# Six windowed-attention layers: the token shift by DMA, the residual in place, the feed forward unrolled, and the layers joined without barriers

## The chip, the cores and the metric

The kernel runs on one core of a Trainium2 chip. TensorE (PE) multiplies matrices, VectorE (DVE), ScalarE (ACT) and GpSimd (POOL) do the elementwise work, and SyncE (SP) issues most DMAs. Every engine has its own program; they meet through semaphores alone. The metric is the time of one execution in device microseconds (us), lower being better.

## The reference

A model on x of 4 sequences of 1024 tokens with 128 channels: a windowed attention, a feed forward and a top-k attention, each with a residual and a layer norm, and then the part that the change is about, six layers (`DEPTH = 6`):

```python
for i in range(DEPTH):
    x = attn_layer(shift_tokens(x), Wqkv[i], q_scale[i], k_scale[i], Wo[i]) + x
    x = ffn_layer(shift_tokens(x), ln_g[i], ln_b[i], W1[i], b1[i], W2[i], b2[i]) + x
```

`shift_tokens` keeps channels 0 to 63 of a token and takes channels 64 to 127 from the token before it in its sequence (zeros for the first). `attn_layer` projects to queries, keys and values of 16 heads of 64, scales queries and keys to unit norm, rotates them by position, lets each window of 32 tokens see itself and the window before it, and projects 1024 columns back to 128. `ffn_layer` is a layer norm, a product with W1 to 2 x 341 columns, `a * gelu(gate)`, and a product with W2. A last layer norm is taken of the six layers' output plus their input.

## The kernel before

X holds the 4096 tokens in SBUF, as 32 tiles of 128 tokens (`T = 32`), a token on each partition. Two buffers hold the shifted input with channels on partitions: XS for an attention, XT for a feed forward. Three stages come first (attention, feed forward, top-k attention), then the six layers in a hardware loop over the layers, on each engine in its own function: `deep_sync`, `deep_pool`, `deep_tensor`, `deep_scalar`, `deep_vector`.

The attention of a layer is a pipeline over the tiles (`rounds`, L807), written out tile by tile. Round k takes the scores of tile k, the values and output of tile k-1, queries and values of tile k+1, keys of tile k+2. On PE a round is: scores of the first eight heads (a mask product L1079, 32 small products L1082), a projection (L1016), scores of the other eight, a projection, values (L1116), transposed keys (L1054), transposed probabilities (L1094), output projection (L1126), projections, the transposed new x (`turn_x`, L1134), transposed queries (L1062), transposed probabilities of the second half, a projection. ACT takes the exponentials (L1262, eight instructions for each half of the heads) and copies results out of PSUM: squares L1225, the output `keep_out` L1287, keys L1245 and L1246, queries L1252, probabilities `keep_p` L1274, values L1237, and the new x into XT shifted by a column (`keep_x`, L1280 and L1281). DVE takes the row maxima (L1384), multiplies them into a bias (L1394), inverts the sums (L1412), normalises (L1405), does rotations and norms, and adds the residual into a buffer of its own (L1421), from where POOL copies it into X (L956). POOL also does the powers (L929, L937) and two additions (L943, L949). SP moves the values of each tile into window order, ten DMAs for a tile (`windows` and `next_window`), which the values product of PE waits for.

The feed forward takes eight groups of 512 tokens (`walk_groups`, L815), four of them in a hardware loop: PE turns a group of XT back to tokens on partitions (`group_turn`, L1159), DVE takes its mean and variance and centres it, PE turns it again (`group_back`, L1164), ACT scales it with the layer norm's factors into XT, PE multiplies with W1 (three chunks of gate L1190 and `a` L1191), ACT takes the gelu (L1321), DVE the gated product (L1472), PE multiplies with W2 (L1205), DVE adds the residual (L1478) into a buffer, POOL copies it into X (L980), and PE and ACT turn it into XS (L1171, L1312 and L1313). The order on each engine is the order of the code; no scheduler changes it. `layer_barrier` (L799) holds all five engines at the start of each attention and of each feed forward.

## Time and profile before

| what | us |
|---|---|
| three runs | 4901.12, 4904.38, 4913.83 (median 4904.38) |
| the profiled execution | 4900.16 |
| its span, first to last instruction | 4898.40 |
| PE busy | 4382.4 (89% of the span) |
| ACT busy | 3403.0 (69%) |
| DVE busy | 3355.5 (69%) |
| POOL busy | 2242.2 (46%) |
| mean granted TensorE clock | 0.956 of full speed |

All rows are from the profiled execution, in us from the start of its span. An engine's busy share is a mean over stages that differ; the rows below are therefore taken stage by stage: the rounds of the six attentions, the stretch from the last scores of a layer to the first scores of the next, and the stretch behind the last scores of the last layer.

### The profile page before, as it was taken

To read this page: it belongs to the slowest core of one execution; us is meant where nothing else is said; L and a number is where in the kernel's file an instruction comes from. 1 tells how busy PE (TensorE), PEld (TensorE's weight loads), DVE (VectorE), ACT (ScalarE), POOL (GpSimd) and SP (SyncE) were. 2 spreads that over 40 slices of the span, in tenths; PEclk is the share of its full clock that TensorE was granted. 3 is DMA by queue.
4 is the path that set the end of the run, shared out by engine and by line. 5 is a ranking of instruction groups with operands and counts; after the bars stand their busy time and mean duration, and the time that the engine had idled before them with its cause. 6 is when DMAs were issued, how large, how long until landed. Compare 5 with 4: busy or idle time off the path is not lost.

```text
span 4898.4 us, 169315 instructions
## 1 busy us (share of the span) xinstructions
PE 4382.4 (89%) x68987; PEld 3042.4 (62%) x68987; DVE 3355.5 (69%) x6986; ACT 3403.0 (69%) x9956; POOL 2242.2 (46%) x1185
## 2 busy tenths in 40 slices
PE   6999987759999799998899988999889998899986
PEld 4888864436666566665566665666656666566664
DVE  5777776567777477774677756777557775577765
ACT  4666642338888388884688856888658886488872
POOL 0000000026666266662566635666346664366652
PEclk9999988879999899999999998999989999999998
DMA  1000000012222022221222211222112222022221
GB/s 55 1 2 2 1 19 0 0 30 65 69 70 68 29 62 70 64 71 36 59 69 65 72 45 50 67 68 71 54 34 70 71 65 70 23 71 66 69 66 49
DMA packets 167610, 243.73 MB, mean 50 GB/s; under 512 B 41180, under 2 KB 65440, under 8 KB 165664
## 3 DMA queue, kind: packets, MB, share of 16 engines
q1 hardware_dynamic: 166816, 232.71, 17.9%
q8 instruction: 551, 9.03, 0.8%
q14 instruction: 243, 1.99, 0.1%
HBM read 27.06 MB, written 4.19 MB: 6 GB/s over the span
## 4 chain that ended last, share of the span: by engine, by line
PE 42%; ACT 24%; issue 12%; DVE 3%; POOL 2%; ACTq 0%; DVEq 0%; DMA 0%; POOLq 0%; SPq 0%
PE ps L1016 13%; ACT arena L1262 11%; PE ps L1116 8%; PE ps L1082 8%; ACT arena L1246 4%; ACT arena L1225 3%; ACT arena L1287 3%; PE ps L1205 3%; PE ps L1190 3%; PE ps L1191 3%; PE ps L1079 2%; ACT arena L1274 1%; PE ps L1054 1%; PE ps L1126 1%; ACT XT L1281 1%
## 5 line engine op out<-in xcount | busy, mean ns | idle before, releaser
L1262 ACT ACTIVATE arena<-ps,arena 128x64 f32<-128x64 f32 x3072 | 1197.3, 418 | 256.1 <-DVE arena L1394 256.0
L1016 PE MATMUL ps<-Wqkv,XS 128*128 128x512 f32 x2304 | 1222.2, 633 | 70.0 <-ACT XT L1281 36.3
L949 POOL TENSOR_TENSOR arena<-arena 128x1024 f32<-128x1024 f32 x192 | 452.1, 2355 | 882.9 <-DVE arena L1357 882.9
L1262 ACT ACTIVATION_READ_ACCUMULATOR arena<-ps,arena 128x1 f32 x3072 | 673.3, 219 | 0.0
L937 POOL TENSOR_TENSOR arena<-arena,half 128x16 f32<-128x16 f32 x192 | 563.0, 2932 | 126.4 <-ACT arena L1262 112.4
L929 POOL TENSOR_TENSOR arena<-arena,half 128x16 f32<-128x16 f32 x192 | 556.7, 2899 | 75.5 <-DVE arena L1368 75.5
L1016 PEld LDWEIGHTS ps<-Wqkv,XS 128*128 128x128 f32 x2304 | 375.5, 195 | 289.2 <-issue 219.9
L1116 PEld LDWEIGHTS ps<-arena 64*64 64x64 f32 x24576 | 392.4, 136 | 212.4 <-issue 211.9
L1365 DVE TENSOR_REDUCE floored<-arena 128x16 f32<-128x1024 f32 x384 | 466.7, 1215 | 78.1 <-ACT arena L1225 77.8
L1116 PE MATMUL ps<-arena 64*64 64x32 f32 x24576 | 422.2, 221 | 73.7 <-issue 68.4
L1082 PEld LDWEIGHTS ps<-arena 64*32 64x32 f32 x24576 | 364.8, 107 | 181.2 <-issue 180.1
L1357 DVE TENSOR_TENSOR arena<-ps,rope_l 128x1024 f32<-128x1024 f32 x384 | 465.4, 1212 | 0.0
L1225 ACT ACTIVATE arena<-ps 128x1024 f32<-128x1024 f32 x384 | 405.2, 1055 | 74.4 <-PE ps L1016 74.3
L943 POOL TENSOR_TENSOR arena<-arena 128x1024 f32<-128x1024 f32 x192 | 452.3, 2356 | 0.0
L1384 DVE TENSOR_REDUCE arena<-ps 128x8 f32<-128x512 f32 x384 | 263.0, 685 | 273.0 <-PE ps L1082 271.0
L1082 PE MATMUL ps<-arena 64*32 64x64 f32 x24576 | 433.8, 218 | 9.3 <-issue 8.4
L1126 PE MATMUL ps<-Wo,arena 128*128 128x128 f32 x3072 | 388.9, 281 | 6.6 <-ACT arena L1287 6.6
L201 POOL TENSOR_TENSOR rstd<-ve,half 128x4 f32<-128x4 f32 x32 | 34.1, 1065 | 782.9 <-DVE ve L179 782.9
L1126 PEld LDWEIGHTS ps<-Wo,arena 128*128 128x128 f32 x3072 | 371.9, 198 | 7.3 <-ACT arena L1287 7.3
L408 ACT ACTIVATE arena<-arena 128x256 f32<-128x256 f32 x512 | 253.3, 498 | 125.5 <-DVE arena L451 125.5
L1376 DVE TENSOR_TENSOR arena<-arena 128x1024 f32<-128x1024 f32 x192 | 235.0, 1224 | 130.4 <-POOL arena L943 129.9
L1287 ACT COPY arena<-ps 128x1024 f32<-128x1024 f32 x192 | 195.3, 1017 | 142.3 <-PE ps L1116 132.1
(182 smaller groups left out, 7943.0 us busy)
## 6 DMA issues: line engine op xcount, KB each, us to landing
arena<-arena SPq DMA_DIRECT2D x1152, 128.0 KB
arena<-arena SPq DMA_DIRECT2D x768, 64.0 KB, 2.1
Wqkv<-in_L_ffn_Wqkv SPq DMA_DIRECT2D x7, 1536.0 KB, 6.6
Wo<-in_L_ffn_Wo SPq DMA_DIRECT2D x7, 512.0 KB, 7.4
X<-in_L_attn_x SPq DMA_DIRECT2D x4, 512.0 KB, 6.1
out_x<-X SPq DMA_DIRECT2D x8, 256.0 KB, 2.3
out_x<-arena SPq DMA_DIRECT2D x8, 256.0 KB, 2.2
W<-in_L_ffn_W SPq DMA_DIRECT2D x6, 341.0 KB
```

What stands on the lines that cost most here:

```text
L929: nc.gpsimd.tensor_tensor(out=D_rn[:, 1, :], in0=D_ssq[:, 1, :], in1=half[:, 0:HEADS], op=ALU.pow).then_inc(d_rn_k, 1)
L937: nc.gpsimd.tensor_tensor(out=D_rn[:, 0, :], in0=D_ssq[:, 0, :], in1=half[:, 0:HEADS], op=ALU.pow).then_inc(d_rn_q, 1)
L943: nc.gpsimd.tensor_tensor(out=D_t1[:, 1, :], in0=D_t1[:, 1, :], in1=D_t2[:, 1, :], op=ALU.add).then_inc(d_k_add, 1)
L949: nc.gpsimd.tensor_tensor(out=D_qk[:, 0, :], in0=D_t1[:, 0, :], in1=D_t2[:, 0, :], op=ALU.add).then_inc(d_q, 1)
L1016: return nc.tensor.matmul(ps[:, 2 * j + c, :], XS[:, n * P:n * P + P], Wqkv[:, at], start=True, stop=True)
L1082: ins = nc.tensor.matmul(ps[WIN * w:WIN * w + WIN, 6 + e, 64 * c:64 * c + 64], D_qT[at, c, WIN * w:WIN * w + WIN], D_kT[at, n % 2, c, WIN ...
L1116: ins = nc.tensor.matmul(ps[64 * e:64 * e + 64, 4 + g, P * j + WIN * w:P * j + WIN * w + WIN], D_vw[key, n % 2, w, d:d + DH], D_pT[key, e, ...
L1126: ins = nc.tensor.matmul(ps[:, 4, 0:P], D_oT[:, c % 2, c // 2, :], Wo[:, c, :], start=(c == 0), stop=(c == PAIRS - 1))
L1225: nc.scalar.activation(D_sq[:, j, :], banks(2 * j, 2), ACT.Square).then_inc(done, 1)
L1262: ins = nc.scalar.activation(D_p[:, 64 * at:64 * at + 64], ps[:, 6 + e, 64 * c:64 * c + 64], ACT.Exp, bias=D_bias[:, at:at + 1], scale=D_r ...
L1357: nc.vector.tensor_tensor(t1, q, cos.to_broadcast([P, HEADS, DH]), ALU.mult).then_inc(done, 1)
L1365: nc.vector.tensor_reduce(floored[:, j, :, 0], D_sq[:, j, :].rearrange(heads, h=HEADS), AX_X, ALU.add).then_inc(d_sum_k if j else d_sum_q, 1)
```

## The change

The feed forward's shifted input is no longer made by PE and ACT (`turn_x`, `keep_x`, the transposed `group_turn`). It is copied by SP with tokens on partitions, from X into `XM`, which lies in the space of XT: three DMAs for four tiles (`move`), the second of them over 127 partitions, in pieces of 64 numbers. DVE reads XM from SBUF. The residuals are added in X itself, so that POOL's two copies go. The eight groups are written out, with two sets of gate buffers (`E_h`, gated in place) and no inner loop. There are no barriers between the layers. The last tile of an attention and the first two groups of its feed forward are written in one order, and so are the last two groups and the first projections of the next layer; the same start of a layer (`next_layer(-1)` and its like) stands ahead of the loop, and the last layer makes one too, which nothing reads. The weights come by three semaphores instead of two. The copy of the six layers' input that the last norm adds is loaded by ACT at the end of the loop, into XM, instead of by SP. The last norm is written out.

```diff
-ARENA = 23552
+ARENA = 23680
...
+        E_own = carve(5 * GTOK)
+        E_h = [[E_own[:, c * GTOK:(c + 1) * GTOK] for c in range(3)],
+               [D_p[:, 0:GTOK], D_p[:, GTOK:2 * GTOK], E_own[:, 3 * GTOK:4 * GTOK]]]
+        E_xnT = [E_own[:, 4 * GTOK:5 * GTOK], D_pT_flat[:, 0:GTOK]]
+        XM = XT[:, 0:COLS].rearrange("p (t d) -> p t d", t=T)
...
-        def layer_barrier(eng, l, half_of):
-            barrier(eng, 5 * (BEFORE + half_of) + 10 * l)
-            apart(eng)
...
+            def move(l, g):
+
+                sp.wait_ge(d_x1, T * l + GT * (g + 1))
+                apart(sp)
+                if g >= 2:
+                    sp.wait_ge(d_moved[g % 2], 24 * NG * l + 48 * (g // 2))
+                    apart(sp)
+                tiles = slice(GT * g, GT * g + GT)
+                last = GT - g % 2
+                load(XM[:, tiles, 0:64], X[:, tiles, 0:64], d_moved[g % 2])
+                load(XM[1:P, tiles, 64:P], X[0:P - 1, tiles, 64:P], d_moved[g % 2])
+                load(XM[0:1, GT * g + 1:GT * g + 1 + last, 64:P], X[P - 1:P, GT * g:GT * g + last, 64:P], d_moved[g % 2])
...
-                sp.wait_ge(s_wload, 64 * l + 64)
-                apart(sp)
-                layer_barrier(sp, l, 1)
...
+                    next_window(l, k)
+                    if k + 1 < T:
+                        windows(l, k + 1)
+                    if k and k % GT == 0:
+                        move(l, k // GT - 1)
...
+                move(l, NG - 1)
+                sp.wait_ge(d_y, T * l + T)
+                apart(sp)
+                load_output(bass.ds((l + 1) % DEPTH, 1))
+                windows(l, T)
+                sp.wait_ge(e_y, NG * l + NG)
+                apart(sp)
...
-                def turn_x(n):
-                    if not inside(n):
-                        return
-                    pe.wait_ge(d_x1, T * l + n + 1)
-                    apart(pe)
-                    nc.tensor.transpose(ps[:, 5, 0:P], D_x1[:, n % 2, :], ident[:, :]).then_inc(d_xT_ps, 1)
...
-                    project_keys(k + 2, 0)
-                    turn_x(k - 1)
-                    project_keys(k + 2, 1)
-                    project_values(k + 1, 0)
...
+                for g in range(NG - 2):
+                    hidden(l, g + 1, 0)
+                    if g:
+                        group_x(l, g - 1)
+                    hidden(l, g + 1, 1)
+                    group_back(l, g + 2)
+                    hidden(l, g + 1, 2)
+                    group_y(l, g)
...
-                def keep_x(n):
-                    if not inside(n):
-                        return
-                    act.wait_ge(d_xT_ps, T * l + n + 1)
-                    nc.scalar.copy(XT[0:64, n * P:n * P + P], ps[0:64, 5, 0:P])
...
+            act.wait_ge(e_xn, NG * DEPTH)
+            act.wait_ge(s_x0, 16 * NG)
+            for b in range(B):
+                act.dma_start(XM[:, TB * b:TB * b + TB, :], out_v[:, TB * b:TB * b + TB, :]).then_inc(s_x0, 16)
+            act.wait_ge(s_x0, 16 * NG + 16 * B)
+            barrier(act)
...
-                    nc.vector.tensor_tensor(D_x1[:, None, n % 2, :], X[:, n:n + 1, :], ps[:, None, 4, 0:P], ALU.add).then_inc(d_x1, 1)
...
+                x = X[:, n:n + 1, :]
+                nc.vector.tensor_tensor(x, x, ps[:, None, 4, 0:P], ALU.add).then_inc(d_x1, 1)
...
+            def statistics(l, g):
+                u = g % 2
+                r = Steps(dve, e_chain)
+                r.turn(NG * l + g, 2 * GT)
+                dve.wait_ge(d_moved[u], 24 * NG * l + 48 * (g // 2 + 1))
+                if g:
+                    dve.wait_ge(d_moved[1 - u], 24 * NG * l + 48 * ((g - 1) // 2 + 1))
+                apart(dve)
+                for j in range(GT):
+                    r.add(nc.vector.bn_stats(st[:, u, j, :], XM[:, GT * g + j, :]))
+                r.wait()
...
```

In a round of PE, from the first transposed probabilities to the last projection, before (`ps` is PSUM, `Wo` and `Wqkv` the weights, XS the shifted input):

```order
L1091 REGISTER_ALU
L1094 MATMUL ps<-ident,arena 128x128 x4
L1126 MATMUL ps<-Wo,arena 128x128 x8
L1016 MATMUL ps<-Wqkv,XS 128x512
L1134 MATMUL ps<-ident,arena 128x128
L1016 MATMUL ps<-Wqkv,XS 128x512 x2
L1062 MATMUL ps<-ident,arena 128x128 x8
L1091 REGISTER_ALU
L1094 MATMUL ps<-ident,arena 128x128 x4
L1016 MATMUL ps<-Wqkv,XS 128x512
```

The same place after:

```order
L1065 REGISTER_ALU
L1068 MATMUL ps<-ident,arena 128x128 x4
L1096 ISA
L1098 MATMUL ps<-Wo,arena 128x128 x8
L994 MATMUL ps<-Wqkv,XS 128x512 x3
L1038 MATMUL ps<-ident,arena 128x128 x8
L1065 REGISTER_ALU
L1068 MATMUL ps<-ident,arena 128x128 x4
L994 MATMUL ps<-Wqkv,XS 128x512
```

`turn_x` (L1134) is gone from between the projections, and with it the place where PE waited for `keep_x` before the last one.

SP in a round that ends a group of four tiles, before (`arena` holds the values and their windows):

```order
L830 DMA arena<-arena 32x512
L830 DMA arena<-arena 64x512 x3
L830 DMA arena<-arena 32x512
L830 DMA arena<-arena 64x512 x3
L830 DMA arena<-arena 32x512 x2
L861 REGISTER_ALU
```

And after:

```order
L816 DMA arena<-arena 32x512
L816 DMA arena<-arena 64x512 x3
L816 DMA arena<-arena 32x512
L816 DMA arena<-arena 64x512 x3
L816 DMA XT<-X 128x4x64
L816 DMA XT<-X 127x4x64
L816 DMA XT<-X 1x3x64
L816 DMA arena<-arena 32x512 x2
L846 REGISTER_ALU
```

The three DMAs of a move (`XT<-X`) stand behind the windows of the next tile and ahead of the two pieces that `next_window` loads for the tile after.

PE at the last tile of a layer, before (`xn` holds a centred group):

```order
L1126 MATMUL ps<-Wo,arena 128x128 x8
L1134 MATMUL ps<-ident,arena 128x128
L1091 REGISTER_ALU
L1094 MATMUL ps<-ident,arena 128x128 x4
L1105 REGISTER_ALU
L1116 MATMUL ps<-arena 64x32 x64
L1126 MATMUL ps<-Wo,arena 128x128 x8
L1134 MATMUL ps<-ident,arena 128x128
L137 REGISTER_ALU
L1159 MATMUL ps<-ident,XT 128x128 x4
L1179 ISA
L1164 MATMUL ps<-ident,xn 128x128 x4
```

PE at the same place after:

```order
L1088 MATMUL ps<-arena 64x32 x64
L1104 MATMUL ps<-ident,xn 128x128 x4
L1065 REGISTER_ALU
L1068 MATMUL ps<-ident,arena 128x128 x4
L1098 MATMUL ps<-Wo,arena 128x128 x8
L1113 ISA
L1116 MATMUL ps<-arena,W 128x512
L1117 MATMUL ps<-arena,W 128x512
L1065 REGISTER_ALU
L1068 MATMUL ps<-ident,arena 128x128 x4
L1116 MATMUL ps<-arena,W 128x512
L1117 MATMUL ps<-arena,W 128x512
```

The first transposes and products of the feed forward (L1104, L1116, L1117) have moved in between the parts of the last tile, the barrier (L137) and the transposes of XT are gone.

PE at the end of a layer, before:

```order
L1188 REGISTER_ALU
L1190 MATMUL ps<-XT,W 85x512
L1191 MATMUL ps<-XT,W 85x512
L1171 MATMUL ps<-ident,arena 128x128 x4
L1201 REGISTER_ALU
L1205 MATMUL ps<-W,arena 128x128 x12
L1171 MATMUL ps<-ident,arena 128x128 x4
L1010 REGISTER_ALU
L1010 COMPARE_AND_BRANCH
```

And after:

```order
L1120 REGISTER_ALU
L1126 MATMUL ps<-W,arena 128x128 x12
L804 REGISTER_ALU
L994 MATMUL ps<-Wqkv,XS 128x512 x2
L1131 REGISTER_ALU
L1134 MATMUL ps<-ident,X 128x128 x4
L1030 REGISTER_ALU
L1032 MATMUL ps<-ident,arena 128x128 x8
L994 MATMUL ps<-Wqkv,XS 128x512 x2
L1038 MATMUL ps<-ident,arena 128x128 x8
L1147 REGISTER_ALU
L1147 COMPARE_AND_BRANCH
```

The queries', values' and next keys' projections (L994) and the turned keys and queries (L1032, L1038) of the next layer stand among and behind the last W2 products (L1126) and ahead of the branch; before, they stood behind the branch and a barrier.

## Rows read from the trace of the kernel before

**Rows 1.** Windows: sums of 186 rounds, of five layer joins, and the tail

```profile
sum 2985.86, PE 2827.66 PEld 1944.39 DVE 2240.58 ACT 2563.76 POOL 1983.24; mean PE 471.28 PEld 324.07 DVE 373.43 ACT 427.29 POOL 330.54
...
sum 671.86, PE 539.64 PEld 353.66 DVE 298.63 ACT 250.84 POOL 171.90; mean PE 107.93 PEld 70.73 DVE 59.73 ACT 50.17 POOL 34.38
...
4750.29:4898.40 148.11, 93.99 (x813) 64.46 (x811) 73.96 (x260) 44.51 (x91) 30.79 (x39) 0.79 0.16 51
```

**Rows 2.** Timeline of PE over one round: start, busy us, instructions

```profile
2015.25 0.39 PE L1079 MATMUL ps<-mask_win,identb 128*128 128x512 bf16 x1
...
2018.89 1.12 PE L1016 MATMUL ps<-Wqkv,XS 128*128 128x512 f32 x2
2019.95 2.07 PE L1116 MATMUL ps<-arena 64*64 64x32 f32 x128
2021.95 1.09 PE L1054 MATMUL ps<-ident,arena 128*128 128x128 f32 x8
2022.88 0.60 PE L1094 MATMUL ps<-ident,arena 128*128 128x128 f32 x4
2023.31 1.95 PE L1126 MATMUL ps<-Wo,arena 128*128 128x128 f32 x16
...
2025.96 0.27 PE L1134 MATMUL ps<-ident,arena 128*128 128x128 f32 x1
2026.07 1.88 PE L1016 MATMUL ps<-Wqkv,XS 128*128 128x512 f32 x4
...
2028.66 0.60 PE L1094 MATMUL ps<-ident,arena 128*128 128x128 f32 x4
2029.49 1.10 PE L1016 MATMUL ps<-Wqkv,XS 128*128 128x512 f32 x2 [0.23 <-ACT XT L1281]
2030.57 0.39 PE L1079 MATMUL ps<-mask_win,identb 128*128 128x512 bf16 x1
```

**Rows 3.** Timelines of DVE and ACT over the same round

```profile
2017.58 0.17 DVE L1394 TENSOR_TENSOR arena<-arena 128x8 f32<-128x8 f32 x1
2017.87 0.40 ACT L1262 ACTIVATE arena<-ps,arena 128x64 f32<-128x64 f32 x1 [1.33 <-DVE arena L1394]
...
2022.08 1.02 ACT L1287 COPY arena<-ps 128x1024 f32<-128x1024 f32 x1
...
2027.59 0.20 DVE L1412 RECIPROCAL arena<-arena 128x8 f32<-128x8 f32 x1 [0.65 <-ACT arena L1262]
```

**Rows 4.** Timeline of PE in the round before: a stop

```profile
2006.14 0.55 PE L1116 MATMUL ps<-arena 64*64 64x32 f32 x23 [0.54 <-issue]
```

**Rows 5.** Timeline of PE over one group of a feed forward

```profile
1626.64 1.03 PE L1190 MATMUL ps<-XT,W 128*128 x2
...
1631.80 0.60 PE L1159 MATMUL ps<-ident,arena 128*128 128x128 f32 x4
1632.23 0.60 PE L1171 MATMUL ps<-ident,arena 128*128 128x128 f32 x4
...
1633.11 2.84 PE L1205 MATMUL ps<-W,arena 128*128 128x128 f32 x24
1635.79 1.02 PE L1190 MATMUL ps<-XT,W 128*128 x2
```

**Rows 6.** Chain of waits where a layer ends

```profile
1693.36 2.75 issue
```

**Rows 7.** DVE's timeline where the last norm begins

```profile
4858.69 0.69 DVE L1490 TENSOR_TENSOR arena<-X,arena 128x512 f32 x1 [0.88 <-DVEq L136]
```

**Rows 8.** The page: packets, MB, share of 16 engines; DMA issues, KB, us to landing

```profile
q1 hardware_dynamic: 166816, 232.71, 17.9%
...
out_x<-X SPq DMA_DIRECT2D x8, 256.0 KB, 2.3
...
arena<-out_x SPq DMA_DIRECT2D x1, 0.5 KB, 8.7
```

**Rows 9.** DMA queues from 1066.7 to 1069.1, where one store of X lands

```profile
q1 hardware_dynamic: 528, 0.26, 38.6%
```

More of the change, by code:

```diff
@@ L1007, in deep_tensor @@
+            barrier(pool)
+            for g in range(NG):
+                pool.wait_ge(o_z, g + 1)
+                nc.gpsimd.tensor_tensor(out=rstd[:, g % 2, :], in0=ve[:, g % 2, :], in1=half[:, 0:GT], op=ALU.pow).then_inc(o_rstd, 1)
         def deep_tensor(pe):
```

1099 lines of the change are left out of this document (554 added, 545 removed).

## The prediction

> **What bounds the kernel now.** I read the table of stages first, by windows over PE, then the timelines of PE, ACT and DVE inside one stage, then the chain of waits where a layer ends, then the DMA rows.
>
> By windows the span of 4898.40 us falls into four parts [rows 1]: 186 steady rounds, 31 in each of six attentions, from the first scores of a tile to the first scores of the next (2985.86, 16.05 each); five joins, from the last tile's scores to the next layer's first scores (671.86, 134.4 each); the tail behind the last layer's last scores (148.11); and what is left, 1092.57 ahead of the first scores. The change touches the first three, and next to nothing of the fourth.
>
> In a steady round PE is busy for 15.20 of 16.05 us (2827.66 / 186, [rows 1]), so PE looks like the bound. The timelines say something finer. A round without a disturbance takes 15.32 us (2015.25 to 2030.57, [rows 2]), and in it two engines wait for each other [rows 3]: ACT waits 1.33 us for DVE's bias of 2017.58 and starts at 2017.87; DVE waits 0.65 us for ACT's exponentials before it inverts at 2027.59. From the end of the bias (2017.75) to that inverse lie 9.84 us of ACT, and the remaining 5.48 of the 15.32 are DVE's way from an inverse to the next bias. This ring closes without PE, but for one place: ACT's copy of the output (L1287) starts at 2022.08, just when PE's values end (2019.95 + 2.07 = 2022.02), and so stands for about 0.1. The ring alone would take 15.22. The mean of 16.05 comes from every second round, in which PE stops in the middle of a product and waits for nothing the profile shows (0.54 us, [rows 4]); with short rounds of 15.32 the others must take 2 x 16.05 - 15.32 = 16.78. In these PE is the bound.
>
> In a join PE is busy for only 107.9 of 134.4 us [rows 1]: 26.5 us idle. A part of them is the loop's end, a gap of 2.75 us that the chain has as "issue" [rows 6]; the others are barriers and the cold start and end of two pipelines.
>
> **The change part by part.**
>
> *Rounds: turn_x and keep_x leave.* PE's transposed x costs 0.11 us (2025.96 to 2026.07, [rows 2]). Its copy by ACT is what PE's last projection waits for: from turned probabilities to that projection are 0.83 us (2028.66 to 2029.49), where the same transposes elsewhere are followed after 0.43 (2022.88 to 2023.31): 0.40 more. With some 0.1 for the refill behind a wait, PE's round falls by 0.62 to 14.7. A short round then hits the ring: 15.32 to 15.22, 0.10 less. A long round gains the 0.62, and as PE now has 0.5 us of slack against the ring, a part of a stop (I take a quarter of the slack, 0.14) also disappears in it: 0.76. The mean is 0.43, over rounds 1 to 30 of six layers (round 0 has no transposed x): 180 x 0.43 = 77 us. Bounds: nothing, if longer stops eat it; all rounds at the ring's 15.22, 186 x 0.83 = 154. I take 77, the only one that uses both kinds of round as they are. POOL's copies and DVE's target change nothing here: neither engine is waited for at these places.
>
> *Rounds: the moves come.* Seven of a layer's eight are issued in a round, behind the windows of the next tile. Their pieces are 256 bytes; the trace has no such transfer. Of the 512-byte pieces of X's stores, 528 packets took 38.6% of 16 engines over 2.4 us, 28 ns each [rows 9]; the mean packet of the big queue took 84 ns (0.179 x 16 x 4898.4 / 166816, [rows 8]). How the 508 pieces of the second copy are spread over the DMA engines no row shows. Spread over 16 they land in the 2.3 us of the stores [rows 8]; on a single engine they take 14.2 us at 28 ns, 42.7 at 84. What stands behind a move on SP are the two pieces that `next_window` loads; PE wants them in its values 2 rounds and 4.7 us later (2019.95 - 2015.25), so 2 x 16.05 + 4.7 = 36.8 us, and 34.5 if they land in 2.3. At 28 ns, the row that is nearest in size and kind, everything is hidden: I take 0, and 42.7 as the upper end (rival four).
> On this the Trainium skill, in "DMA: Bandwidth & Descriptors", section "Why a DMA increments its semaphore by 16 and not by 1", states that a DMA from SP uses the largest number of engines up to 16 that divides its slowest dimension, which makes one engine of 127 partitions. No row here shows it; by that rule the single-engine numbers of the sentences before hold, and by an even spread the 2.3 us.
>
> *Joins.* I build the new join from PE's work, as rows have it. The last tile's attention: two times scores (3.64 less the projection of 0.86 between them: 2.8), two times values (2.0) and output (1.8 to 1.95), two times turned probabilities (0.43) [rows 2]: 11.3. Eight groups: W1 5.16 (1626.64 to 1631.80), two transposes of 0.44, W2 2.68 (1633.11 to 1635.79) [rows 5]; the third transposes, L1159, go: 8.72 each, 69.7. The next layer's first queries, values and two tiles of keys: eight projections of 0.92 (1.88 for two, [rows 2]) and two turns of 0.93 (2021.95 to 2022.88): 9.2. Together 90.2 of work.
> Waits: at the head, the last tile's second probabilities come after the ring's 12.3 us (2015.25 to 2027.59) plus about a microsecond of inverse, normalising and hand-over, and PE has by then done 10.0 (both scores, one values, one output, a centred group, half of the probabilities, W1's first chunk): some 3.4, and smaller ones of 0.4. At the end PE waits for the keys' copies between turned keys and the next keys' projection (a copy of 128 x 1024 takes 1.02, [rows 3], and stands behind the turn's end and a smaller copy: 2.35), and for the queries' copy before the first scores (1.45). Sum 7.6. The loop's end takes 2.75 on each engine [rows 6], 1.45 of it beside that last wait: 1.3. Four stops like that of [rows 4]: 2.2. The new join is 90.2 + 7.6 + 1.3 + 2.2 = 101.3, 33.1 less than 134.4; five joins give 165. Bounds: PE's work alone, 44 a join, 221; and a join in which the ends overlap half as well (rival two).
> The statistics read XM from SBUF. The last move is issued when the last tile's residual is done; its group is due on DVE only four groups later (4 x 8.7), and even 14.2 us are covered by that.
>
> *Tail and start.* Before, the last norm begins at 4858.69 [rows 7], 108.4 after the last scores, and takes 39.7 to the end of the span. Now the last layer makes a next layer's front as well, and ACT issues the load of the input behind its last copy, some 98.5 after the scores (101.3 without the branch and the last wait); the load lands 8.7 later [rows 8], uncovered, then the norm: 98.5 + 8.7 + 39.7 = 146.9, against 148.1: 1 us. Bounds: a quicker load 7, a later one -9. At the start POOL no longer waits for the stores of X (2.3, [rows 8]) before the first layer: 2.
>
> *Sum.* 77 + 165 + 1 + 2 = 245. The profiled span becomes 4653, its execution with the 1.8 around it (4900.16 - 4898.40) 4655. That execution is 4.2 under the median of the runs: **4660 us**.
>
> **The rivals.**
>
> One: the rounds give nothing. PE's stops come from its stream of instructions, as they come in the middle of a product with nothing awaited [rows 4]; if they are a rate that PE can't outrun, a shorter round only makes them longer. Against it speaks that every second round has none. 4660 + 77 = 4737.
>
> Two: the ends overlap badly. The engines run their code in the written order, and a gelu that stands behind an exponential, or a product behind turned probabilities, is held by it. If the third transposes go (8 x 0.44 = 3.5) and half of the 26.5 idle us [rows 1], a join takes 118: 16.7 x 5 = 83 more than forecast, 4743. For it: the last tile's ring has no next tile to cover it. Against: 8 groups of PE's work stand ready.
>
> Three: the stops vanish in PE's new slack, and every round runs at the ring's 15.22: 154 instead of 77, 4583. For it: the slack of 0.5 is about a stop's 0.54. Against: a stop hits PE where the ring waits for it, too.
>
> Four, slower than before: the second copy of a move is one engine's work at the mean packet's 84 ns. It takes 42.7 us against the 34.5 that its followers on SP may have; 8.2 us late, 42 times, 344: about 5004. From 68 ns a piece it begins to cost, from 34.5 + 245/42 = 40.3 us, 79 ns a piece, the kernel is slower than before. Against it: the 84 are a mean over mostly larger packets, and the small ones took 28 [rows 8, 9].
> The one-engine rule of "DMA: Bandwidth & Descriptors" in the Trainium skill is what this rival needs, but by itself it costs nothing: the price of a piece decides.
>
> **How the numbers follow.** Forecast 0.52, rival one 0.15, two 0.10, three 0.13, four 0.08; 0.02 for a result near no change. Faster by over 0.3% (about what a measurement of this kernel can tell from no change) are the forecast and rivals one to three: 0.90; slower 0.09, same 0.01. The range goes from 4580, just under rival three, to 4760, over rivals one and two, and leaves out rival four and a join at its work alone together with short rounds.
>
> **What would show it.** By the same windows: rounds with a mean near 15.6, short ones near 15.2, no wait for ACT ahead of PE's last projection; if rounds stay at 16.05, rival one, if all are 15.2, rival three. Joins near 101 with PE busy for about 90; 118 with waits of PE for ACT or DVE inside the feed forward is rival two. Waits of ACT's values copy or of PE's values for a DMA, in the rounds behind every fourth, are rival four. The prediction is wrong if the sum of the joins falls by less than 80, or a round that carries a move is longer than its neighbours by over 1 us.

## The result, and the profile after

The changed kernel takes 4704.25 us (median of four runs, 4696.04 to 4711.24); on the same chip the kernel before took 4909.1 (4901.12 to 4923.74). The ratio is 0.9579, with a 95% interval of 0.9550 to 0.9608: 205 us saved, where 245 were forecast. On the median of 4904.38 that the prediction started from the ratio makes 4698; forecast were 4660, in a range that reached to 4760.

The windows of the profile after, cut at the same places as [rows 1]: first the sum over the 186 rounds, then the first of the five joins and their sum, then the tail. Columns: length, busy time (and instructions) of PE, PE's weight loads, DVE, ACT, POOL, granted clock, DMA share, GB/s.

```profile
sum 2927.18, PE 2791.24 PEld 1931.43 DVE 2249.95 ACT 2463.93 POOL 1945.32; mean PE 15.01 PEld 10.38 DVE 12.10 ACT 13.25 POOL 10.46
...
1579.56:1683.91 104.35, 94.39 (x811) 60.98 (x811) 58.83 (x153) 49.81 (x94) 24.84 (x20) 0.97 0.17 49
...
sum 526.56, PE 477.02 PEld 310.74 DVE 292.83 ACT 248.47 POOL 123.23; mean PE 95.41 PEld 62.15 DVE 58.57 ACT 49.69 POOL 24.65
...
4548.31:4703.07 154.76, 96.08 (x811) 63.29 (x809) 85.88 (x266) 49.82 (x94) 35.35 (x28) 0.82 0.21 60
```

| stretch | before | after | saved | forecast |
|---|---|---|---|---|
| start, to the first scores | 1092.57 | 1094.57 | -2.0 | 2 |
| 186 rounds | 2985.86 | 2927.18 | 58.7 | 77 |
| five joins | 671.86 | 526.56 | 145.3 | 165 |
| tail | 148.11 | 154.76 | -6.7 | 1 |
| span | 4898.40 | 4703.07 | 195.3 | 245 |

A join is 105.3 us (526.56 / 5), and PE is busy in it for 95.4: 9.9 idle, where it was 26.5 [rows 1]. A round is 15.74. These are single profiled executions: five of the kernels below leave the rounds as they are after the change, or all but (the copy on POOL, the two ends taken apart, the barrier, the last layer written out), and their 186 rounds sum to 2909 to 2927. A difference of less than 20 us between the rounds of two profiles therefore shows nothing by itself, and what the rounds gained is 59 us against this profile, 59 to 77 against all six. The start was 1086 to 1096 in all these profiles, so its 2 us are nothing either.

**A short round.** PE, DVE and POOL in one undisturbed round after the change (timelines, three engines):

```profile
1354.22 1.09 PE L1032 MATMUL ps<-ident,arena 128*128 128x128 f32 x8 [0.22 <-DVE arena L1379]
...
1360.86 0.66 PE L1068 MATMUL ps<-ident,arena 128*128 128x128 f32 x4
1361.35 1.02 PE L994 MATMUL ps<-Wqkv,XS 128*128 128x512 f32 x2
```

```profile
1350.56 2.35 POOL L943 TENSOR_TENSOR arena<-arena 128x1024 f32<-128x1024 f32 x1
1357.41 2.36 POOL L947 TENSOR_TENSOR arena<-arena 128x1024 f32<-128x1024 f32 x1 [4.50 <-DVE arena L1364]
1359.91 2.91 POOL L939 TENSOR_TENSOR arena<-arena,half 128x16 f32<-128x16 f32 x1
1362.79 2.90 POOL L934 TENSOR_TENSOR arena<-arena,half 128x16 f32<-128x16 f32 x1
1365.66 2.36 POOL L943 TENSOR_TENSOR arena<-arena 128x1024 f32<-128x1024 f32 x1
```

```profile
1352.94 1.23 DVE L1379 TENSOR_TENSOR arena<-arena 128x1024 f32<-128x1024 f32 x1 [1.24 <-POOL arena L943]
...
1356.12 1.21 DVE L1364 TENSOR_TENSOR arena<-ps,rope_l 128x1024 f32<-128x1024 f32 x1
```

From one keys' addition on POOL (L943) to the next are 15.10 us, and hardly anything in between is free (0.14 us ahead of L939 is the largest gap): POOL's addition ends, DVE scales the keys at once (L1379), and works on to the rotated queries (L1364, ending 1357.33); POOL adds them (L947), takes two powers (L939, L934) and adds the next keys. POOL's four instructions are 10.6 us, DVE's way is 4.5. PE stands at the turned keys for 0.22 us, behind L1379. The place where PE waited for `keep_x` [rows 2] has become a step of 0.49 (1360.86 to 1361.35) without a wait.

**The groups of the page** for PE over the whole span (busy, mean ns | idle before, releaser):

```profile
L994 PE MATMUL ps<-Wqkv,XS 128*128 128x512 f32 x2320 | 1188.4, 622 | 15.2 <-ACT arena L1234 10.8
L1088 PE MATMUL ps<-arena 64*64 64x32 f32 x24576 | 417.2, 221 | 65.3 <-issue 65.1
...
L1032 PE MATMUL ps<-ident,arena 128*128 128x128 f32 x1544 | 218.9, 285 | 66.3 <-DVE arena L1379 55.1
```

Of the projections, the page before has:

```profile
L1016 PE MATMUL ps<-Wqkv,XS 128*128 128x512 f32 x2304 | 1222.2, 633 | 70.0 <-ACT XT L1281 36.3
```

The 36.3 us behind ACT's L1281, all in the rounds, are gone. The 55.1 us of waiting for the scaled keys are no news over the whole span: before, the turned keys (L1054) waited 53.1 us for DVE. But then 10 of these lay in the rounds, the rest in the joins and ahead of the loop; now 35 lie in the rounds. The stops in the values product are about as they were (65 us; [rows 4] shows one from before). Below, stops are PE's gaps of over 0.15 us in the rounds that wait for nothing, summed: 71 us here, 85 before.

**Rounds with and without a stop.** Leaving out the first round of each layer, 180 rounds are left. Before, 92 of them have a stop, most of them every second round, and take 16.61 us in the mean; the 88 without take 15.35. After, 63 have a stop, at no fixed distance, and take 16.58; the 117 without take 15.13. So rounds with a stop are as long as they were, and there are fewer of them; in the five kernels named above 61 to 65 have one.

Eight rounds of this profile take 17.9 to 18.9 us. One of them, with its stop and its window (the column after POOL is the granted clock):

```profile
2129.52 0.30 PE L1088 MATMUL ps<-arena 64*64 64x32 f32 x2 [1.63 <-issue]
2121.13:2139.40 18.27, 16.64 (x311) 12.20 (x311) 12.31 (x21) 13.63 (x42) 10.89 (x5) 0.91 0.23 60
```

From 2130.3 to 2133.7 the granted clock is 0.50, the lower level of 1.2 GHz, and the turned probabilities and the output's sixteen products take 1.06 and 2.82 us, where 0.60 and 1.95 are usual. In all eight PE had stopped for 1.2 to 1.7 us just before. The profile before has three such rounds, those of the kernels below none to eight; they make much of the spread between profiles.

### The profile page after: what moved, and what is told of

Its sections match the earlier page's. It is cut to its first block, busy times and chain, and to the rows that moved or that the text cites. A ratio compares the mean times of both kernels' runs of the same rounds, so it can differ in the third digit from the quotient of the medians.

```text
span 4703.1 us, 166550 instructions
## 1 busy us (share of the span) xinstructions
PE 4284.0 (91%) x68635; PEld 2985.0 (63%) x68635; DVE 3373.1 (72%) x6994; ACT 3307.2 (70%) x9579; POOL 2160.3 (46%) x914
## 4 chain that ended last, share of the span: by engine, by line
PE 33%; POOL 25%; DVE 12%; issue 10%; ACT 1%; POOLq 0%; DMA 0%; ACTq 0%; DVEq 0%
POOL arena L939 8%; POOL arena L934 8%; PE ps L994 8%; POOL arena L943 6%; PE ps L1098 5%; PE ps L1088 3%; POOL arena L947 3%; DVE arena L1379 3%; PE ps L1032 3%; PE ps L1058 3%; PE ps L1126 2%; PE ps L1116 2%; PE ps L1117 2%; DVE arena L1364 2%; PE ps L1068 2%
## 5 line engine op out<-in xcount | busy, mean ns | idle before, releaser
L994 PE MATMUL ps<-Wqkv,XS 128*128 128x512 f32 x2320 | 1188.4, 622 | 15.2 <-ACT arena L1234 10.8
L947 POOL TENSOR_TENSOR arena<-arena 128x1024 f32<-128x1024 f32 x193 | 454.6, 2356 | 880.7 <-DVE arena L1364 880.7
L939 POOL TENSOR_TENSOR arena<-arena,half 128x16 f32<-128x16 f32 x193 | 567.9, 2942 | 139.1 <-ACT arena L1246 91.0
L934 POOL TENSOR_TENSOR arena<-arena,half 128x16 f32<-128x16 f32 x194 | 563.0, 2902 | 31.7 <-DVE arena L1373 31.7
L994 PEld LDWEIGHTS ps<-Wqkv,XS 128*128 128x128 f32 x2320 | 386.9, 193 | 250.5 <-issue 200.5
L943 POOL TENSOR_TENSOR arena<-arena 128x1024 f32<-128x1024 f32 x193 | 454.3, 2354 | 96.8 <-DVE arena L1364 96.8
L1364 DVE TENSOR_TENSOR arena<-ps,rope_l 128x1024 f32<-128x1024 f32 x387 | 469.3, 1213 | 0.0
L1379 DVE TENSOR_TENSOR arena<-arena 128x1024 f32<-128x1024 f32 x193 | 249.1, 1291 | 205.6 <-POOL arena L943 202.6
L1032 PE MATMUL ps<-ident,arena 128*128 128x128 f32 x1544 | 218.9, 285 | 66.3 <-DVE arena L1379 55.1
```

The lines of the kernel that those rows point to most:

```text
L934: nc.gpsimd.tensor_tensor(out=D_rn[:, 1, :], in0=D_ssq[:, 1, :], in1=half[:, 0:HEADS], op=ALU.pow).then_inc(d_rn_k, 1)
L939: nc.gpsimd.tensor_tensor(out=D_rn[:, 0, :], in0=D_ssq[:, 0, :], in1=half[:, 0:HEADS], op=ALU.pow).then_inc(d_rn_q, 1)
L943: nc.gpsimd.tensor_tensor(out=D_t1[:, 1, :], in0=D_t1[:, 1, :], in1=D_t2[:, 1, :], op=ALU.add).then_inc(d_k_add, 1)
L947: nc.gpsimd.tensor_tensor(out=D_qk[:, 0, :], in0=D_t1[:, 0, :], in1=D_t2[:, 0, :], op=ALU.add).then_inc(d_q, 1)
L994: return nc.tensor.matmul(ps[:, 2 * j + c, :], XS[:, t * P:t * P + P], Wqkv[:, at], start=True, stop=True)
L1364: nc.vector.tensor_tensor(t1, q, cos.to_broadcast([P, HEADS, DH]), ALU.mult).then_inc(done, 1)
```

## The experiments

Twelve runs, in three sets, each set on one chip with the kernel before beside it. Ratios are to the kernel before of the same set, so that they can be held against 0.9579. "Rounds" is the sum of the 186 rounds in the run's profile.

**POOL's copy back in.**

```diff
                     add_queries(l, k + 1)
+                    if k:
+                        pool.wait_ge(d_x1, T * l + k)
+                        apart(pool)
+                        nc.gpsimd.tensor_copy(D_again[:, None, :], X[:, k - 1:k, :])
                     norm_queries(l, k + 1)
```

> The changed kernel, and on GpSimd in each round a copy of the new x (128x128) into a buffer that nothing reads, between the queries' addition and the queries' power, where the kernel before had its copy. Theory A (a short round of 15.11 us is the ring of GpSimd's two additions and two powers, 10.6 us, and of VectorE's way from the scaled keys to the rotated queries, 4.5 us): the copy and its hand-overs (0.3 to 0.4) lengthen the short rounds to 15.3 to 15.5, the 186 rounds by 25 to 50 us, the time to 4730 to 4755. Theory B (the forecast's: the short round is the ring of ScalarE and VectorE, GpSimd is not waited for): short rounds stay at 15.1, the time within 8 us of the changed kernel's 4704.

Measured: ratio 0.9575 (0.9532 to 0.9619), rounds 2927.1, short rounds 15.15 instead of 15.11. The time is theory B's; theory A's price is refuted. It does not yet say where the ring closes: L939 waits for ACT's exponentials as well (the gap of 0.14 us ahead of it), so that a copy of 0.29 us could vanish there but for 0.05 us a round; the run with the keys' addition on DVE decides. The copy that the change removed was worth nothing, as forecast.

**turn_x and keep_x back in.**

```diff
+                elif 2 <= n < T:
+                    pe.wait_ge(d_xT, NX * l + n - 1)
+                    apart(pe)
                 ins = project(2, c, n)
...
                     if k + 2 < T:
                         project_keys(l, k + 2, 0)
+                    if k:
+                        pe.wait_ge(d_x1, T * l + k)
+                        apart(pe)
+                        nc.tensor.transpose(ps[:, 5, 0:P], X[:, k - 1, :], ident[:, :]).then_inc(d_xT_ps, 1)
...
                     keep_p(l, k, 0)
+                    if k:
+                        act.wait_ge(d_xT_ps, NX * l + k)
+                        nc.scalar.copy(D_xT[0:64, 0:P], ps[0:64, 5, 0:P])
+                        nc.scalar.copy(D_xT[64:128, 1:P + 1], ps[64:128, 5, 0:P]).then_inc(d_xT, 1)
```

> The changed kernel, and in each round again the transposed new x on TensorE and ScalarE's two shifted copies of it (into a buffer that nothing reads), with the last projection waiting for them as before. Theory B (the forecast's: turn_x and keep_x are all that the rounds gave): the rounds' sum goes back by about 59 us, short rounds to 15.3 or more, the time to about 4763. Theory A: TensorE has 0.2 us of wait for the keys in a short round, which takes up a part; short rounds grow by 0.2 to 0.4, long ones by 0.2 to 0.6, the sum by 30 to 60, and with the copy's run the two don't add up to more than 59 by much: only one of them can set a round.

Measured: ratio 0.9738 (0.9715 to 0.9762). The windows over its rounds, and the line of its page for the projections:

```profile
sum 2986.32, PE 2832.12 PEld 1948.67 DVE 2251.67 ACT 2564.16 POOL 1945.48; mean PE 15.23 PEld 10.48 DVE 12.11 ACT 13.79 POOL 10.46
```

```profile
L997 PE MATMUL ps<-Wqkv,XS 128*128 128x512 f32 x2320 | 1220.6, 628 | 50.5 <-ACT arena L1311 38.3
```

The rounds are back at 2986.3, where they were before the change (2985.86, [rows 1]), short rounds at 15.34, and PE waits 38.3 us for the copies again. So the transposed x and the wait for its copies account for what the rounds gave: 59 us by these two profiles, 59 to 77 by the spread. The mix is not quite that of before: 75 rounds have a stop and take 16.85, 105 take 15.32. The joins grew too, by 15 us, although the edit does nothing in them: the stops in the last two values products of a layer went from 6.7 to 13.9 us in sum. So PE's stops move when instructions are added ahead of them.

**The keys' addition on DVE.**

```diff
-                    add_keys(l, k + 1)
                     add_queries(l, k + 1)
...
                     bias(l, k, 0)
+                    dve.wait_ge(d_rot_k, T * l + k + 2)
+                    nc.vector.tensor_tensor(D_t1[:, 1, :], D_t1[:, 1, :], D_t2[:, 1, :], ALU.add).then_inc(d_k_add, 1)
                     row_max(l, k, 1)
```

> The changed kernel with the addition of the keys' two rotated halves (128x1024) moved from GpSimd (2.36 us) to VectorE (about 1.2), between the first bias and the second row maximum of a round, where VectorE waits for TensorE's scores. Theory A: the ring through GpSimd loses 2.36 us and gains 1.2 at most, so the short rounds fall to what TensorE needs, 14.7, and the rounds' sum by 30 to 70 us: 4635 to 4675. Theory B: GpSimd is not in the ring, VectorE is; its longer way from an inverse to a bias makes the rounds the same to 0.6 us longer: 4700 to 4810.

Measured: ratio 0.9544 (0.9520 to 0.9567), rounds 2896.9, short rounds around 15.0. POOL in one round, and PE:

```profile
1344.69 2.36 POOL L947 TENSOR_TENSOR arena<-arena 128x1024 f32<-128x1024 f32 x1 [6.43 <-DVE arena L1363]
1347.52 2.91 POOL L939 TENSOR_TENSOR arena<-arena,half 128x16 f32<-128x16 f32 x1 [0.47 <-ACT arena L1245]
1350.40 2.90 POOL L934 TENSOR_TENSOR arena<-arena,half 128x16 f32<-128x16 f32 x1
1359.72 2.36 POOL L947 TENSOR_TENSOR arena<-arena 128x1024 f32<-128x1024 f32 x1 [6.42 <-DVE arena L1363]
```

```profile
1341.61 1.09 PE L1031 MATMUL ps<-ident,arena 128*128 128x128 f32 x8
...
1356.64 0.55 PE L1031 MATMUL ps<-ident,arena 128*128 128x128 f32 x3
```

POOL is free for 6.4 us, the turned keys stand behind nothing (their wait for the scaled keys in the rounds fell from 35 to 11 us), and a round is 15.03 (1341.61 to 1356.64). The ring was there and is gone, but under it lies PE, busy for all of the 15.03 and not for 14.7. So theory A has the ring and theory B falls, but the price is 0.08 us a short round. That is some 10 us in all, not 30 to 70. The 30 us that this profile's rounds lie under those of the changed kernel's are mostly something else: the first rounds of the layers are 8.5 shorter in sum, and the rest is within the spread (the sum is 8 us below the lowest with the ring, 2905). The intervals of the two ratios overlap, so the times show no gain by themselves.

**Without the moves** (the feed forward takes whatever its buffer holds).

```diff
-                    if k and k % GT == 0:
-                        move(l, k // GT - 1)
...
-                move(l, NG - 1)
...
-                dve.wait_ge(d_moved[u], 24 * NG * l + 48 * (g // 2 + 1))
```

> The changed kernel without the moves and the waits for them: the feed forward then takes what lies in its buffer instead of the shifted x. Forecast: a move costs nothing, as all of it is hidden: 4704, within 8 us, rounds with a move as long as others. Rival: the 508 pieces that go one after another (about 14 ns each in the trace, 7 us) hold up the windows or TensorE's instruction blocks: the rounds' sum falls by 10 to 30 us, and the mean stop of TensorE (0.86 us) towards the 0.73 of the kernel before.

Measured: ratio 0.9557 (0.9537 to 0.9577), rounds 2910.7. That is inside the spread of the rounds of single profiles, so the forecast's nothing stands, and a price of a few us can't be told from it. In the changed kernel a round with a move takes 15.75 us in the mean, the rounds on either side of it 15.62 and 15.49; without the moves the same rounds take 15.62, 15.56 and 15.48. What a move does on the queues can be seen in the trace of the changed kernel, in a stretch where only its second copy runs (DMA queues: packets, MB, share of 16 engines), and in SP's timeline:

```profile
q1 hardware_dynamic: 336, 0.09, 7.7%
```

```profile
1182.14 8.78 SPq L816 DMA_DIRECT2D XT<-X  x3
1191.02 2.04 SPq L816 DMA_DIRECT2D arena<-arena  x2
```

The stretch is 5.0 us (1185.3 to 1190.3): 336 packets in it are one each 14.9 ns, and 7.7% of 16 engines is the work of 1.2 engines, 18 ns a packet. The first copy of the same move, over 128 partitions, has its 512 pieces through in 0.75 us (1184.1 to 1184.85), with 16 engines busy for 78%. So the 508 pieces do go one after another, in about 7.6 us, and hold up the two pieces of `next_window` for about that long; 34.5 were free. The trace doesn't name the engines.
As far as it goes, that agrees with the rule of the Trainium skill, "DMA: Bandwidth & Descriptors", section "Why a DMA increments its semaphore by 16 and not by 1", by which 127 partitions go to a single engine.

**The move's copy split.**

```diff
-                load(XM[1:P, tiles, 64:P], X[0:P - 1, tiles, 64:P], d_moved[g % 2])
+                load(XM[1:113, tiles, 64:P], X[0:112, tiles, 64:P], d_moved[g % 2])
+                load(XM[113:P, tiles, 64:P], X[112:P - 1, tiles, 64:P], d_moved[g % 2])
```

> The changed kernel with the copy over 127 partitions split into one over 112 and one over 15. Theory C (the run without moves was 16 us shorter in the rounds because 508 pieces one after another stand in the way of TensorE's instruction blocks): the pieces spread out, TensorE's stops in the rounds fall from 71 us towards the 58 of the run without moves, the rounds' sum by 8 to 17 us. Rival: the price is that of SP's further DMAs, or a spread of single runs: stops and rounds within 5 us of the changed kernel, or up by some us for the fourth DMA.

Measured: ratio 0.9562 (0.9538 to 0.9586), rounds 2905.8, stops in the rounds 62 us. SP issues the four DMAs of the first move in 4.7 us here, where the three took 8.78. The rounds are 3 us below the spread of the five kernels above, and the stops of those are 64 to 71 us, without moves 58. `best_a` below has the split beside the keys on DVE, and there it shows nothing: rounds 2900.2 and stops 74.5 us, against 2896.9 and 73.5 with the keys on DVE alone. So theory C isn't shown, and what it could be worth is less than the spread.

**The last tile apart from the first group.** The orders of PE, ACT and DVE put all of the last tile ahead of `group_back(l, 0)`; on PE:

```diff
-                group_back(l, 0)
                 turn_p(l, T - 1, 0)
                 project_out(l, T - 2)
+                turn_p(l, T - 1, 1)
+                values(l, T - 1)
+                project_out(l, T - 1)
+                group_back(l, 0)
                 hidden(l, 0, 0)
-                turn_p(l, T - 1, 1)
                 hidden(l, 0, 1)
-                values(l, T - 1)
                 hidden(l, 0, 2)
-                project_out(l, T - 1)
                 group_back(l, 1)
```

> The changed kernel with the last tile of a layer finished on TensorE, ScalarE and VectorE before the first group of the feed forward begins: one of its two mixed ends undone. From the durations in its trace the first group's products would start some 25 us after the last scores and the second group's at 31 instead of 21.8: joins of 113 to 116 instead of 105.3, 40 to 55 us over five joins and about 9 more in the tail, 4745 to 4770. Rival: the barriers' and the branch's time was the gain, not the mixing: joins within 3 us of 105.3.

Measured: ratio 0.9723 (0.9694 to 0.9753), joins 117.7 (sum 588.3), tail 167.9. PE at that place:

```profile
1598.79 3.78 PE L1098 MATMUL ps<-Wo,arena 128*128 128x128 f32 x16 [1.11 <-ACT arena L1260]
1606.71 1.11 PE L1104 MATMUL ps<-ident,xn 128*128 128x128 f32 x4 [4.15 <-DVE xn L1435]
1608.86 2.07 PE L1116 MATMUL ps<-arena,W 128*128 128x512 f32 x2 [1.03 <-ACT arena L1266]
```

The first W1 product starts 27.7 us after the last scores (at 1581.15) instead of 9.5. Mixing the head gives 12.4 us a join and 13 in the tail. It is somewhat more than the waits: behind two of them PE runs at a granted clock of 0.50 to 0.51 (1598.7 to 1602.6 and 1608.8 to 1611.0), two W1 products take 2.07 and the output's sixteen 3.78 instead of 1.02 and 1.95.

**The next layer's projections behind the feed forward.**

```diff
-                project_keys(l, T, 0)
-                project_keys(l, T, 1)
                 hidden(l, NG - 1, 0)
...
                 group_x(l, NG - 1)
+                project_keys(l, T, 0)
+                project_keys(l, T, 1)
```

(and the queries', the values' and what follows them on ACT and DVE.)

> The changed kernel with the next layer's projections, and what follows them on ScalarE and VectorE, behind the whole feed forward: the other mixed end undone. The way from the keys' projection over squares, rotation, norm, power and scaling to the turned keys is some 11 us, of which now all but 2 lie beside the last two groups; without, some 4 us more a join: joins of 108 to 111, 15 to 28 us over five, and as much more in the tail as a join. Rival: TensorE's work there is late anyway, no more than 1 us a join.

Measured: ratio 0.9689 (0.9667 to 0.9710), joins 114.8 (sum 573.9), tail 160.7. PE waits for the scaled keys with nothing left to do:

```profile
1661.04 5.32 PE L994 MATMUL ps<-Wqkv,XS 128*128 128x512 f32 x12
1675.17 1.97 PE L1032 MATMUL ps<-ident,arena 128*128 128x128 f32 x8 [8.82 <-DVE arena L1379]
```

9.5 us a join, about twice what was expected. 8.8 us of the way through squares, rotation, norm and power are open here, where 1.8 were, and behind them the turned keys run at a granted clock of 0.50 (1.97 us instead of 1.09).

**One barrier a layer.**

```diff
                 turn_queries(l, T)
+                barrier(pe, 5 * (BEFORE + 1) + 5 * l)
```

(on all five engines at the end of the loop's body.)

> The changed kernel with one barrier of all five engines at the end of each layer's loop body. TensorE now begins the first scores beside GpSimd's last power (2.9 us, ends 2.5 us after the first scores begin) and its branch beside ScalarE's copy; a barrier puts both on the path: 4 to 7 us a join, 20 to 35 over five, and some of it back in the first round, which waits for that power anyway. Rival: the first round waits for the same things, so joins grow and the first rounds of a layer shrink by the same: a sum of joins and first rounds within 5 us.

Measured: ratio 0.9631 (0.9605 to 0.9658), joins 111.7 (sum 558.4), 6.4 more each; the first rounds of layers two to six take 16.5 to 17.7 us instead of 18.6 to 18.9, together 9 less. So of a barrier's 32 us in the joins 23 are left: part of what the joins gained is given back by the first rounds. That these wait there for GpSimd's last power was expected and is argued; the run shows only that they are shorter behind a barrier.

**The last layer written out, without the next layer's front.**

```diff
-            with pe.Fori(0, DEPTH) as l:
+            with pe.Fori(0, DEPTH - 1) as l:
+                layer(l)
+            layer(DEPTH - 1, True)
...
+                if not last:
+                    project_keys(l, T, 0)
```

(so on every engine; the load of the input goes to SP, behind the last centred group.)

> The changed kernel with the last layer written out by itself, without the next layer's projections, norms, keys and loads that nothing reads, and with the input of the six layers loaded by SyncE as soon as the last group is centred. Theory: the tail was 6.7 us longer than before because the last norm stands behind that front (105 us after the last scores) and a load (10.7 us); without both it begins some 90 us after the last scores, the tail falls from 152 to 155 us to 126 to 134, the time by 18 to 28 us. Rival: the load's landing or TensorE's last products set the norm's start anyway: tail within 8 us of 153.

Measured: ratio 0.9498 (0.9483 to 0.9514), tail 127.7. In the changed kernel the last norm starts 115.9 us after the last scores (4664.23 against 4548.31), here 89.1 (4616.28 against 4527.18). ACT's load and DVE's first sum of the changed kernel, then DVE's first sum here:

```profile
4653.53 4.69 ACTq L1336 DMA_DIRECT2D XT<-out_x  x4
```

```profile
4664.23 0.69 DVE L1527 TENSOR_TENSOR arena<-X,XT 128x512 f32<-128x512 f32 x1 [7.38 <-ACTq L136]
```

```profile
4616.28 0.69 DVE L1572 TENSOR_TENSOR arena<-X,XT 128x512 f32<-128x512 f32 x1 [1.99 <-ACTq L136]
```

The theory holds: 27 us of the tail were the front that nothing reads and the load behind it. The ratio fell by more, 40 us; what is beyond the tail lies in the rounds and the start of this profile, within their spread.

**The values product in two halves.**

```diff
+                    if k:
+                        values(l, k - 1, (0, 1))
                     project_queries(l, k + 1, 1)
                     if k:
-                        values(l, k - 1)
+                        values(l, k - 1, (2, 3))
```

> The changed kernel with TensorE's values product cut in two, the second half behind the projection of the next queries that stood ahead of both. Theory E: the stops come where TensorE runs through many short instructions in a row (scores, then values, some 500 in 6 us); a projection in between gives the next instructions time, the stops in the rounds fall from 58 to 71 us in sum to under 45, the rounds' sum by 10 to 30 us. Rival: the sum of the stops depends on the number of instructions alone: 58 to 71 again, rounds as before or longer by what the queries' squares come later.

Measured: ratio 0.9534 (0.9517 to 0.9551), rounds 2905.3, stops in the rounds 51.4 us (0.61 a stop, where it was 0.86). The stops are as many as they were and shorter, though not as far as expected, and none is followed by a drop of the clock. The rounds are 22 us under the changed kernel's, but only 4 under the lowest of the spread, so what this gives in time isn't shown; that the ring through POOL takes up a part of it would fit and isn't shown either.

The traces do show where the stops lie. Counting all instructions of PE (products, weight loads and its sequencer's) from the first scores of a layer, every one of the 83 stops of the changed kernel's rounds, and of the 116 before, is within two instructions of a place that returns every 256. Of the 444 such places in the changed kernel's rounds, 160 end a block of 256 that went by in under 4 us: 65 of them have a stop, of 1.02 us in the mean. Of the other 284, 18 have one, of 0.28. That is theory E's picture, though not all of it (with the product cut, 216 blocks take under 4 us and end in 73 stops, of 0.66), and it says why added instructions move the stops.

**All together.** `best_a` has the keys' addition on DVE, the split move and the last layer written out:

> Keys' addition on VectorE, split moves and the written-out last layer together: the gains add up if they lie in different stretches, 15 to 30 us in the rounds and 18 to 28 in the tail: 35 to 55 us under the changed kernel, a ratio to before of 0.946 to 0.951. Rival: in the rounds nothing is gained beyond the spread of profiles, then 18 to 28 and 0.952 to 0.954.

Measured: 4634.89, ratio 0.9434 (0.9418 to 0.9450); rounds 2900.2, stops 74.5, tail 127.7. `best_b` has the cut values product as well:

> The kernel of the run before, and the cut values product as well. By theory E another 10 to 30 us, a ratio to before of 0.941 to 0.949; by its rival no difference from the run before, within 6 us, or longer.

Measured: 4623.91, ratio 0.9420 (0.9405 to 0.9436), rounds:

```profile
sum 2882.00, PE 2805.20 PEld 1947.38 DVE 2454.18 ACT 2457.57 POOL 1512.40; mean PE 15.08 PEld 10.47 DVE 13.19 ACT 13.21 POOL 8.13
```

The rounds fall by 18 us against `best_a`, with stops of 45.3 instead of 74.5 us, and with one round instead of eight in which the clock falls behind a stop. That cutting the product shows more without the ring is not shown: with the ring it was 22 us between single profiles. By the times alone the two are not told apart. Both beat the changed kernel (0.9579) and the one before.

## Why the prediction came out as it did

*Rounds, 77 forecast, 58.7 measured (59 to 77 by the spread): the right cause, the wrong way through it.* That the transposed x and the wait for its copies are what the rounds give, and POOL's copy nothing, held: put back, they cost 59 us, and the copy none. The step that failed is "A long round gains the 0.62", with its 0.14 on top. The rounds with a stop, which are the long ones, took 16.61 before and 16.58 after: they gained 0.03 and not 0.76. What came instead is that 29 rounds of 180 no longer have a stop. As a sum: 88 rounds without a stop fell by 0.22 each (19 us, where 9 were forecast), 63 with one by 0.03 (2 us), 29 lost theirs and with it 1.48 each (43 us), and the first rounds took 5.5 back; that is 58.7. The forecast had 68 for the long rounds, 45 came, and by another way; that the sum is as near as it is, is luck. Why the stops are fewer is open: blocks of 256 instructions that go by in under 4 us are as many as before (162 and 160), but 93 of them ended in a stop then and 65 now.

"PE's round falls by 0.62 to 14.7" was also too much. Of the 0.40 in one step, 0.23 was a wait [rows 2], and no row or run shows the 0.1 of refill. The transposes' 0.11 and that wait make 0.34, and 15.32 less 0.34 is 14.98, near the 15.03 of the run with the keys on DVE, where PE has nothing to wait for.

Of the rivals, one (the rounds give nothing) is refuted, though its premise, that the stops come from PE's stream of instructions, is what the traces show. Three (all stops vanish) is refuted by the 63 rounds that still have one.

*The ring under the short rounds was the wrong one.* The prediction closed it over ACT and DVE at 15.22 and said that POOL is not waited for; short rounds of 15.11 and 15.03 show that no such ring is that long. The trace of after closes it over POOL and DVE at 15.10, and moving one addition off POOL took PE's wait away. With POOL's copy in it this ring takes 15.15 (the copy's run), 0.17 under the 15.32 before, and nothing in a wait showed it, as PE came last.

*Moves, 0 forecast.* Held within what can be told; the pieces went one after another, at 15 ns, under the 28 of [rows 9]. Rival four had that right and its price, 84 ns, over five times too high.

*Joins, 165 forecast, 145.3 measured: 105.3 us a join instead of 101.3.* The work of 90.2 was 1.5 too little: a join of the run with the keys on DVE that kept the full clock has PE busy for 91.7.

```profile
2155.10:2257.12 102.02, 91.72 (x811) 59.60 (x810) 58.82 (x153) 49.43 (x93) 24.82 (x20) 1.00 0.16 46
```

In the first join PE waits 8.5 us (7.6 forecast) and stops 1.5 (2.2 forecast), and the branch costs nothing of its own (1.3 forecast), as it lies beside the last copy. Missing was the clock at the end. PE's timeline at the end of that join, and the windows over it (granted clock as above):

```profile
1674.51 1.09 PE L1032 MATMUL ps<-ident,arena 128*128 128x128 f32 x8 [1.81 <-DVE arena L1379]
1677.07 3.78 PE L994 MATMUL ps<-Wqkv,XS 128*128 128x512 f32 x4 [1.47 <-ACT arena L1234]
1680.64 1.92 PE L1038 MATMUL ps<-ident,arena 128*128 128x128 f32 x8
1683.91 0.39 PE L1055 MATMUL ps<-mask_win,identb 128*128 128x512 bf16 x1 [1.35 <-ACT arena L1238]
```

```profile
1672.70:1677.00 4.30, 1.09 (x8) 0.86 (x8) 3.07 (x3) 3.25 (x5) 1.71 (x2) 0.92 0.34 89
1677.00:1680.60 3.60, 3.53 (x4) 1.41 (x5) 0.00 (x0) 0.01 (x1) 1.88 (x1) 0.50 0.56 151
```

After 3.3 us of waiting in two pieces the granted clock is 0.50: two projections take 3.57 instead of 1.72 and the turned queries 1.9 instead of 1.0, 2.8 us together. So 90.2 forecast and 1.5, 2.8 of clock, 8.5 of waits and 1.5 of stops make 104.5, against 104.35 measured; the others differ by stops and clock (0.94 to 0.97 in the mean of a join). A second surprise sits in the middle: DVE's centring of a group takes 2.90 instead of 1.11 while POOL scales the position tables, in all six layers, and 1.11 in the other seven groups.

```profile
1612.86 1.11 DVE L1435 TENSOR_SCALAR xn<-XT,mv,rstd 128x128 f32<-128x128 f32 x4
...
1621.57 2.90 DVE L1435 TENSOR_SCALAR xn<-XT,mv,rstd 128x128 f32<-128x128 f32 x4
```

PE waits 1.6 us for it, in this join once. With it the waits in the middle and at the end are 1.6 and 4.6, the head's only 2.3 instead of 3.8. Rival two, badly mixed ends and joins of 118, is refuted by joins of 104 to 107, and the runs show what mixing is worth: undoing one end costs 12.4, the other 9.5 us a join, a barrier 6.4 (4.6 with the first rounds); these are three separate changes of the changed kernel and need not add up.

*Tail, 1 forecast, -6.7 measured.* The load was to be issued 98.5 us after the last scores and came at 105.2, being behind a front as long as a join's, and the norm starts 10.7 after that and not 8.7; ACT alone takes 4.7 us to issue four loads. The forecast counted the front but at the price of a too quick join.

*First rounds.* They grew from 17.8 to about 18.7, 5 us over six layers, inside the rounds' sum. With a barrier they are shorter by 9 us, so a part of what the joins no longer wait for seems to be waited for here. The prediction had no term for it.

## What to carry to other kernels

When a wait is removed, the next ring can already be there, here 0.2 us below and showing no wait: add up every engine's instructions along each loop of semaphores, POOL's too, before giving the wait's length away as slack. Read a wait from the idle time in its row and not from the difference of two steps. A mean over two kinds of round can fall because there are fewer of the long kind: count them before saying that each got shorter. Where loops are joined, mixing both ends gave more here than leaving out a barrier, and a front that the last pass makes for nobody was worth 27 us of 4700.

## What the runs showed of the hardware that was not expected

- Two waits of 1.81 and 1.47 us at the end of a join are followed by a granted clock of 0.50 for about 5 us, so that they cost nearly their own length again. In the rounds a single stop of 1.2 to 1.7 us was enough for eight drops of 3.4 us.
- A copy over 127 partitions moved its 256-byte pieces one at a time, at 14.9 ns a piece, 7.6 us in all; the copy ahead of it, over 128 partitions, had its 512 pieces through in 0.75 us.
- PE's stops (0.6 to 0.9 us in the mean, 45 to 85 us in all rounds together) lie where its stream has run through a further 256 instructions, mostly where these took under 4 us. They shift with instructions elsewhere: with the transposed x put back, those in the joins' values doubled; with a projection between two halves of the values product, the mean stop fell from 0.86 to 0.61.
- DVE's centring of a group took 2.90 us instead of 1.11 in all six places where GpSimd ran its multiplications of the position tables beside it.
